# Graph attention in two layers: the last weighted sum with a bank of its own ahead of two x1 transposes, and four smaller moves

**Trace summary.** How to read it: one execution, slowest core, us unless ns; L and a number is a source line. 1 busy time by engine, 2 the same in 40 slices (tenths; PEclk the granted TensorE clock), 3 DMA queues, 4 the chain that set the end, 5 groups by cost and what they waited for, 6 DMA issues and landing times.

```text
span 239.0 us, 7320 instructions; the slowest of 8 cores (236.1 to 239.0 us)
## 1 busy us (share of the span) xinstructions
PE 205.2 (86%) x3010; PEld 178.7 (75%) x3010; DVE 199.1 (83%) x473; ACT 182.0 (76%) x283; POOL 47.3 (20%) x77
## 2 busy tenths in 40 slices
PE   8698999999879999979989999699999979899000
PEld 8355779898559999979857887577789979899000
DVE  2789898967989989999988799975799899897860
ACT  2679699767469999988898896456599999786260
POOL 2313565424600000000043344713000000000000
PEclk9979999999999999999999999979999999999755
DMA  5999204103980000202000000020200000000023
GB/s 135 264 313 342 98 3 125 51 4 110 326 266 7 3 3 3 90 3 90 4 1 3 0 3 0 0 90 1 90 3 0 7 0 3 3 4 5 0 94 90
DMA packets 7522, 15.76 MB, mean 66 GB/s; under 512 B 795, under 2 KB 3132, under 8 KB 7228
## 3 DMA queue, kind: packets, MB, share of 16 engines
q1 hardware_dynamic: 7068, 14.98, 20.1%
q10 hardware_dynamic: 416, 0.27, 0.4%
HBM read 13.15 MB, written 2.10 MB: 64 GB/s over the span
## 4 chain that ended last, share of the span: by engine, by line
DVE 31%; ACT 26%; PE 12%; issue 10%; DVEq 8%; ACTq 4%; DMA 3%; POOLq 2%; POOL 2%; SPq 0%
ACT alpha L829 11%; PE ps L1049 5%; DVE weights L1480 5%; DMA x_cols<-in_xT_halves 3%; DVE alpha L1267 2%; DVE gated_lo L1295 2%; DVE weights L1475 2%; DVE edge L1240 2%; ACT edge L650 2%; PE ps L1160 2%; PE ps L1076 1%; ACTq L705 1%; DVE prod_full L1485 1%; DVE weights L1344 1%; ACT ps L622 1%
## 5 line engine op out<-in xcount | busy, mean ns | idle before, releaser
L1160 PE MATMUL ps<-step_rhs,weights 128*128 128x130 f16 x1024 | 82.6, 219 | 4.1 <-DVE weights L1480 4.0
L1160 PEld LDWEIGHTS ps<-step_rhs,weights 128*128 128x128 f16 x1024 | 63.4, 97 | 5.3 <-DVE weights L1480 2.9
L1164 PE MATMUL ps<-edge_rhs,edge 128*128 128x65 f16 x768 | 67.3, 193 | 0.0
L829 ACT ACTIVATE alpha<-weights,dst_steep 128x1024 bf16<-128x1024 f32 x58 | 62.3, 1136 | 3.4 <-DVE weights L1480 2.8
L1164 PEld LDWEIGHTS ps<-edge_rhs,edge 128*128 128x128 f16 x768 | 58.8, 97 | 0.0
L1049 PE MATMUL ps<-x_parts,weights 128*128 128x256 f16 x384 | 46.2, 279 | 2.0 <-DVE weights L1344 1.1
L1049 PEld LDWEIGHTS ps<-x_parts,weights 128*128 128x128 f16 x384 | 37.6, 100 | 7.6 <-issue 1.4
L1480 DVE TENSOR_TENSOR weights<-alpha,edge 128x1024 f16<-128x1024 bf16 x58 | 38.3, 685 | 1.2 <-ACT alpha L829 0.9
L526 POOL TENSOR_TENSOR values<-alpha,values 128x896 f16<-128x896 f32 (+6 forms) x14 | 16.5, 1180 | 82.5 <-ACT alpha L638 70.1
L1006 PE MATMUL ps<-cols_hi,gated_hi 128*128 128x512 f16 (+3 forms) x44 | 11.0, 333 | 3.3 <-ACT gated_hi L666 2.0
L1267 DVE TENSOR_TENSOR alpha<-alpha,ps 128x896 f32<-128x896 f32 (+7 forms) x15 | 10.8, 718 | 3.0 <-ACT ps L622 3.0
(11 more groups left out here) (201 smaller groups left out, 381.0 us busy)
## 6 DMA issues: line engine op xcount, KB each, us to landing
adj_cols<-in_adjT SPq DMA_DIRECT2D x9, 512.0 KB, 7.7
adj_cols<-in_adjT_halves SPq DMA_DIRECT2D x6, 512.0 KB, 12.3
x_cols<-in_xT_halves SPq DMA_DIRECT2D x4, 512.0 KB, 5.4
x_rows<-in_x_tiles SPq DMA_DIRECT2D x2, 1024.0 KB, 10.6
out<-prod_leak SPq DMA_DIRECT2D x2, 512.0 KB, 3.3
out<-x_rows SPq DMA_DIRECT2D x3, 256.0 KB, 2.3
adj_cols<-in_adjT_halves SPq DMA_DIRECT2D x2, 256.0 KB, 10.6
W_ext<-in_W SPq DMA_DIRECT2D x1, 256.0 KB, 13.2
```

Of the source, the lines that this page charges most:

```text
L829: nc.scalar.activation(above[:, k % RING, :], src_all[:, h, :], ACT.Relu, bias=dst_steep[:, t, h:h + 1], scale=STEEP).then_inc(above_ready, 1)
L1160: last = nc.tensor.matmul(bank[:, at:at + 2 * F1], step[:, n % STEPS, own], step_rhs[:, part, j, h, :], start=(h >= 1 and i % 3 == 0 and j ...
L1164: last = nc.tensor.matmul(bank[:, at + F1:at + 2 * F1], edge[:, j, own], edge_rhs[:, part, j, h, :], start=False, stop=(j == RT - 1 and pa ...
```

**Old kernel.**

| what | value |
|---|---|
| time, median of 3 runs | 240.06 us (239.92 to 241.4) |
| time of the profiled execution | 240.79 us |
| its span, slowest core (others 236.1 to 238.9) | 239.0 us |
| PE busy | 205.2 us (86%), x3010 |
| DVE busy | 199.1 us (83%), x473 |
| ACT busy | 182.0 us (76%), x283 |
| POOL busy | 47.3 us (20%), x77 |
| chain that ended last | DVE 31%, ACT 26%, PE 12%, issue 10%, DVEq 8% |

**Reference program.**

```python
# x: (16, 1024, 256) float32, adj: (16, 1024, 1024) int32 with values 0 and 1, symmetric, diagonal set
# layer 0
e0 = leaky(einsum('bid,bjd->bij', h * a0, h))           # leaky: x >= 0 ? x : 0.2 x
alpha = where(adj == 1, e0, -max)                       # e1, e2, e3 for adj == 2, 3, 4
x1 = layernorm(x + einsum('bij,bjd->bid', sigmoid(alpha), h) + bias)
# layer 1: H = 4 heads, F = 64
Wh = (x1 @ W).reshape(B, N, H, F)
e = leaky_relu(e_src[:, :, None, :] + e_dst[:, None, :, :], 0.2)   # e_src, e_dst: Wh times a_src, a_dst
alpha = softmax(where(A > 0, e, -1e9), axis=2)
Hout = elu(einsum('bijh,bjhf->bihf', alpha, Wh))
out = layernorm(x1 + Hout)
```

**Change tried.**

1. TensorE, second batch: `add_up(7)` runs right behind `add_up(6)`, ahead of `turn_x1(2)` and `turn_x1(3)`. Its bank is 3 (in both batches) in place of 7, so it waits for `leaked` of tile 7 and no longer for sum 5 to be taken.
2. ScalarE, second batch: the exponential of the first batch's output (`finish_last(0)`) stands behind `squash` of t = 4, where it stood behind that of t = 3; VectorE waits for it ("begin") and uses it inside `take_sum(0)`, behind the statistics of x1 tile 0. By the branches of the loop, ScalarE's `check_adj(0)`, which a batch other than the last ran at t = 4, is no longer reached.
3. Head 2 of the closing batch: `grow_late` (8 relu and 8 exponentials on ScalarE, each scaled by a tile's reciprocal) is gone. VectorE multiplies by the reciprocal, does the relu and the sum as for heads 0 and 1; ScalarE does one exponential (`grow_closing`).
4. The low half of the next x is made in two operations of half the size, at steps 23 and 26 of the heads, in place of one at step 23.
5. Close: VectorE normalises output tiles 4, 5 and 6, ScalarE only tile 7 of the upper half, and the flag is copied ahead of `invert_roots(1)`.

```diff
--- before.py
+++ after.py
@@ -30,7 +30,7 @@
 
 
 CLOSING_STORES = 4
-BY_VECTOR = ((0,), (4, 5))
+BY_VECTOR = ((0,), (4, 5, 6))
 
 
 def stores_counted(batches):
@@ -224,6 +224,9 @@
 
         def score_banks(t):
             return banks(6 if t == 0 else 2 * ((t + 1) % 2), 2)
+
+        def sum_bank(t):
+            return 3 if t == RT - 1 else 6 + t % 2
 
         NODE_ROWS = RT * H
         sd_turned = ps[0:NODE_ROWS, 2, 0:P]
@@ -334,8 +337,6 @@
         closing_divided = sem("closing_divided")
         last_divided = sem("last_divided")
         closing_grown = sem("closing_grown")
-        late_inverted = sem("late_inverted")
-        late_relu = sem("late_relu")
         closing_root = sem("closing_root")
         closing_var = sem("closing_var")
         closing_shift = sem("closing_shift")
@@ -737,9 +738,9 @@
                             far_edge(far)
                     if t == RT - 1:
                         high_alpha(b, t)
-                    if t == 3:
+                    if t == 4:
                         finish_last(0)
-                    elif t == 2:
+                    if t in (2, 3):
                         pass
                     elif closing(b):
                         if t in (5, 6):
@@ -792,18 +793,6 @@
                     if t + 4 < RT:
                         x1_part(t + 4)
                 high_rows()
-
-
-                def grow_late():
-                    act.wait_ge(late_inverted, 1)
-                    for t in range(RT):
-                        last = nc.scalar.activation(closing_out[:, t, H - 2, :], attended[:, t, H - 2, 0:F], ACT.Relu,
-                                                    scale=inv_sum[:, t, H - 2:H - 1])
-                    last.then_inc(late_relu, 1)
-                    for t in range(RT):
-                        last = nc.scalar.activation(closing_exp[:, t, H - 2, :], attended[:, t, H - 2, 0:F], ACT.Exp,
-                                                    scale=inv_sum[:, t, H - 2:H - 1])
-                    last.then_inc(closing_grown, 1)
 
 
                 def grow_closing(h):
@@ -864,7 +853,7 @@
                     if h in (1, 2) and t == 3:
                         prepare_next(1 + h)
                 if closing(b):
-                    grow_late()
+                    grow_closing(H - 2)
                     grow_closing(H - 1)
                 prepare_next(1)
 
@@ -887,7 +876,8 @@
                 normalise_closing(0, range(1, RT // 4))
                 take_roots(1)
                 normalise_closing(0, range(RT // 4, RT // 2))
-                normalise_closing(1, range(3 * RT // 4, RT))
+                normalise_closing(1, (RT - 1,))
+                act.wait_ge(closing_low_ready, 4)
                 act.drain()
                 act.dma_start(out[B - 1].rearrange("(t p) d -> p t d", p=P)[:, 3 * RT // 4:RT, :], x_rows[:, 3 * RT // 4:RT, :]
                               ).then_inc(stored, 16)
@@ -1033,10 +1023,12 @@
                 def add_up(t):
                     pe.wait_ge(masked, b * RT + t + 1)
                     if t == 0 and later(b):
-                        pe.wait_ge(x_split, b)
-                    if t >= 2:
+                        pe.wait_ge(x_split, 2 * b)
+                    if t == RT - 1:
+                        pe.wait_ge(leaked, b * RT + RT - 1)
+                    elif t >= 2:
                         pe.wait_ge(sum_taken, b * RT + t - 1)
-                    total = ps[:, 6 + t % 2, 0:D]
+                    total = ps[:, sum_bank(t), 0:D]
                     if b == 0 and t == 0:
                         terms = [(j, w, 0) for j in range(RT) for w in range(2)] + [(j, 0, 1) for j in range(RT)]
                     else:
@@ -1091,9 +1083,11 @@
                             square_norms()
                         turn_x1(0)
                         turn_x1(1)
-                    if s == 2 and later(b) or s >= 3:
+                    if s == 2 and later(b) or s >= 3 and not (s == RT + 1 and later(b)):
                         add_up(s - 2)
                     if s == RT:
+                        if later(b):
+                            add_up(RT - 1)
                         turn_x1(2)
                         turn_x1(3)
                 for t in range(RT):
@@ -1350,18 +1344,23 @@
                     if t == 0:
                         dve.wait_ge(x_rows_in, b * 16 + 16)
                     dve.wait_ge(summed, b * RT + t + 1)
-                    nc.vector.scalar_tensor_tensor(x1_rows[:, t, :], ps[:, 6 + t % 2, 0:D], 0.5, x_rows[:, t, :],
+                    nc.vector.scalar_tensor_tensor(x1_rows[:, t, :], ps[:, sum_bank(t), 0:D], 0.5, x_rows[:, t, :],
                                                    ALU.mult, ALU.add).then_inc(sum_taken, 1)
 
 
                 def take_sum(t):
                     if b == 0 or t == RT - 1:
                         free_sum(t)
-                    add_last(t)
+                    if t:
+                        add_last(t)
                     if t + 1 < RT:
                         finish_last(("relu", t + 1))
                     dve.drain()
                     nc.vector.bn_stats(stats[:, t, :], x1_rows[:, t, :])
+                    if t == 0:
+                        finish_last(("begin", 0))
+                        add_last(0)
+                        dve.drain()
                     stats_last(t)
                     dve.drain()
                     nc.vector.bn_aggr(moments[:, t, :], stats[:, t, :]).then_inc(var_ready, 1)
@@ -1420,8 +1419,6 @@
                         finish_last(("least", 0))
                     if s == RT:
                         nc.vector.memset(values[:, :, :, F:F1], 1.0).then_inc(ones_set, 1)
-                    if s == 3:
-                        finish_last(("begin", 0))
                     if 0 <= s - 3:
                         take_sum(s - 3)
                     if 0 <= s - 4:
@@ -1514,9 +1511,10 @@
                                                    edge_rhs[:, :, :, h, :].rearrange("p k t f -> p (k t) f"), -1.0, None, ALU.mult)
 
 
-                def split_next_x():
-                    dve.wait_ge(next_x_high, 2 * (b + 1))
-                    nc.vector.tensor_tensor(x_parts[:, 1], x_rows[:], x_parts[:, 0], ALU.subtract).then_inc(x_split, 1)
+                def split_next_x(half):
+                    cut = slice(half * RT // 2, (half + 1) * RT // 2)
+                    dve.wait_ge(next_x_high, 2 * b + half + 1)
+                    nc.vector.tensor_tensor(x_parts[:, 1, cut], x_rows[:, cut], x_parts[:, 0, cut], ALU.subtract).then_inc(x_split, 1)
 
 
                 def take_head(h):
@@ -1577,8 +1575,8 @@
                     if h + 1 < H and t == 7:
                         dve.drain()
                         negate_leak(h + 1).then_inc(rhs_ready, 1)
-                    if b + 1 < B and h == 2 and t == 7:
-                        split_next_x()
+                    if b + 1 < B and n in (2 * RT + 7, 3 * RT + 2):
+                        split_next_x(n // (3 * RT))
                     if h >= 1 and t == 4:
                         take_head(h - 1)
                     if h >= 1 and t == 5:
@@ -1588,8 +1586,13 @@
                     if closing(b) and h == 2 and t == 6:
                         add_closing(0)
                 if closing(b):
+                    dve.drain()
+                    nc.vector.tensor_tensor(attended[:, :, H - 2, 0:F], attended[:, :, H - 2, 0:F],
+                                            inv_sum[:, :, H - 2:H - 1].to_broadcast([P, RT, F]), ALU.mult).then_inc(closing_divided, 1)
                     add_closing(1)
-                    finish_late()
+                    relu_closing(H - 2)
+                    dve.drain()
+                    add_closing(H - 2)
                     dve.drain()
                     for t in range(RT):
                         nc.vector.bn_stats(closing_stats[:, t, 0, :], x_rows[:, t, 0:(H - 1) * F])
@@ -1606,7 +1609,7 @@
                 dve.drain()
                 last = nc.vector.reciprocal(inv_sum[:, :, h], inv_sum[:, :, h])
                 if closing(b) and h == H - 2:
-                    last.then_inc(late_inverted, 1)
+                    pass
                 elif h == H - 1 and not closing(b):
                     last.then_inc(inverted, 1)
                 else:
@@ -1664,15 +1667,6 @@
                 nc.vector.scalar_tensor_tensor(own, closing_exp[:, :, h, :], 1.0, own, ALU.min, ALU.add)
 
 
-            def finish_late():
-                own = closing_out[:, :, H - 2, :]
-                dve.wait_ge(late_relu, 1)
-                nc.vector.tensor_tensor(own, own, x1_by_head[:, :, H - 2, :], ALU.add)
-                dve.wait_ge(closing_grown, H - 1)
-                dve.drain()
-                nc.vector.scalar_tensor_tensor(own, closing_exp[:, :, H - 2, :], 1.0, own, ALU.min, ALU.add)
-
-
             def finish_closing(h):
                 own = closing_out[:, :, h, :]
                 dve.drain()
@@ -1715,14 +1709,14 @@
```

(4 more changed lines are left out.)

**After the run.** Faster: a run takes 0.62% less time than it did.

The changed kernel took 239.13 us in the median of 7 runs, the kernel before 240.41 us in the median of 7 on the same chip. The ratio is 0.9938, with a 95% interval of 0.9919 to 0.9958: 1.5 us faster (1.0 to 1.9), 0.6%, where 3.1 us had been forecast. The median takes in one execution of the changed kernel of 253.17 us, in which two cores ran about 15 us longer at a lower granted clock; the ratio leaves it out. The profiled execution took 238.49 us, and its longest span is 235.5 us.

A forecast was written before the change was run, and what follows sets the result against it. VectorE and TensorE were taken to bind by turns, their program order making the waits. Savings of 1.4 + 0.7 + 0.6 + 0.4 = 3.1 us took 240.06 to 236.9 us, range 235.7 to 239.6.

The forecast's parts named there:

- the exponential: Value stage, second batch: moved behind the scores of t = 4, it frees VectorE about 0.8 us, less an extra drain; counted 0.7.
- the close: End of the kernel: ScalarE's last tile of 0.49 us goes to VectorE, saving 0.4 us.
- the last sum: End of layer 0, second batch: following sum 6 at once in its own bank, it spares VectorE's wait, 1.4 us.
- head 2: Closing batch: done on VectorE, its sum skips 16 small ScalarE operations; statistics end 0.6 us earlier, capped by TensorE's head 3.
- the strongest way to end slower: Value stage: TensorE idles, its clock falls, heads begin slow while VectorE pays for head 2; 3.1 us lost, about 240.9 us.
- the split of x: Next x's halves, made during the heads: splitting them only smooths the steps, 0 to 0.3 us.

**Why the prediction was wrong in its size.**

It summed four savings to 3.1 us (240.06 to 236.9, more exactly 236.96), and 1.5 us (1.0 to 1.9) were measured. The direction was right. Two of the four terms, the exponential and the close, could not be found in the time; two, the last sum and head 2, stood about as forecast; and two effects were not in the sum at all.

**The last sum, forecast at 1.4 us: size right, mechanism half right. It is the main cause of the measured gain.** Put into the kernel before alone, the early last sum with a bank of its own made it 1.35 us faster (239.44 us, ratio 0.9944). The prediction gave as the reason that VectorE waits 1.36 us for that sum. That wait was only on cores whose clock had fallen: in the profile of before, TensorE stood idle for 2.22 us on all 8 cores, then ran the 24 matmuls of the last sum in 2.78 us on 3 cores (the high level, 2.4 GHz) and in 4.1 to 4.5 us on 5 (partly at 1.2 GHz). The granted clock from 152 to 161 us was 0.81 on each of the 5 and 1.00 on each of the 3. On the 3, VectorE took the last sum at once behind the normalisation ahead of it, and 3.6 us lay between sums 6 and 7 both before and after. So the part removes a fall of the clock, not a wait of every core. That its price still came out is in part luck: the 5 cores were also the 5 slowest, with spans of 238.2 to 239.0 us against 236.1 to 237.5, and 1.3 to 1.45 us less on each would leave the longest at about 237.6 (an estimate from these spans). With all other parts of the change in place it shows too: a kernel with the early sum and one normalisation moved took 238.27 us, the changed kernel with the sum put back 240.26 on the same chip, and that normalisation is worth 0.36 us of the 2.0 in the traces. With the sum early, no core showed the fall in the profiles of nine kernels (72 cores), though TensorE still stands idle for 1.49 and 1.00 us a little later: the strongest way to end slower that the prediction named, a fall of the clock in the value stage, did not come. The Trainium skill's page "TensorE: Matmul & The Clock Gate", Part 1, puts the granted clock down to how busy TensorE has been recently. The traces agree in so far as the last sum ran at a fallen clock only with that idle time ahead of it (4.45 us before, 2.78 after); the same 2.22 us left 3 cores at the high level, and what decides between the cores no run here shows.

**The exponential, forecast at 0.7 us: nothing in the stretch where it was to act. This is the step that failed.** It had been argued that VectorE waits 0.8 us less for the scores of t = 4 and that all behind it moves up. The first half is true: the wait fell from 1.47 to 0.65 us. But VectorE's stretch from taking sum 0 to taking sum 6 stayed at 22.1 us on all 8 cores, and it is 22.1 us too with the exponential put back. (The time says less: that kernel had the ratio 0.9937 to before on another chip, against 0.9938, and two idle times of VectorE, 0.7 us in sum, that the changed kernel has not.) In the changed order VectorE's normalisation of x1 tile 0 starts together with an operation of GpSimd. The two engines on the slowest core of the changed kernel, GpSimd first:

```profile
140.61 0.92 POOL L527 TENSOR_TENSOR values<-alpha,values 128x384 f16<-128x384 f32 x1 [2.02 <-ACT alpha L639]
```

```profile
140.60 1.07 DVE L1372 TENSOR_SCALAR x_rows<-x_rows,moments,rstd 128x256 f32<-128x256 f32 x1
141.60 0.55 DVE L1338 TENSOR_TENSOR weights<-ps,edge 128x768 f16<-128x768 f16 x1
```

The normalisation (the row of 1.07 us) ends 0.14 us behind GpSimd's operation and takes 1.06 to 1.07 us on every one of the 8 cores, 0.38 before. In the kernel before it started 0.79 us behind the same operation of GpSimd, when that was nearly done. The delay is 0.69 us; with the extra drain it is the whole gain. Issued ahead of sum 1's statistics, when GpSimd stands idle, the same operation took 0.41 us and the stretch fell to 21.8 us on all 8 cores; the next normalisation then met GpSimd's next operation and took 0.71. Not every operation pays: one of VectorE's statistics that ran wholly inside GpSimd's 0.67 us operation took its usual 0.41 us. The Trainium skill's page "SBUF — State Buffer", section "SBUF: two separate sides", has a rule for this: GpSimd and a VectorE operation that runs in a two-port mode (`tensor_scalar` can), or that has two inputs in SBUF, hold a shared pair of ports exclusively, and the one that comes second is blocked until the other's instruction is done. The traces agree: the normalisation, a `tensor_scalar`, ends 0.14 to 0.15 us behind GpSimd's operation both times, 0.69 us late where it started together with it and 0.33 us late where it met a shorter one 0.11 us behind its start. The prediction moved ScalarE's work and did not ask what GpSimd, which ScalarE feeds, would then run beside.

**Head 2 on VectorE, forecast at 0.6 us: right.** From the taking of head 2 to that of head 3 it is 9.3 us after and 9.9 before, and 9.9 again with head 2 back on ScalarE, which cost 0.6 to 0.8 us of time (ratio 0.9962, against 0.9939 and 0.9928 of the two kernels on the same chip that keep it on VectorE). Before, VectorE waited 0.29 and 1.29 us for ScalarE there; these waits are gone, and a multiply of 0.69 us and a drain have come in.

**The close, forecast at 0.4 us: nothing that can be measured.** With the whole close put back the ratio is 0.9939, the same as with it. In the traces the stretch from the last reciprocal to the end of the span went from 8.25 to 7.97 us in the mean of 8 cores, but among the cores of one kernel it scatters by 0.6 to 1.3 us.

**Not in the sum: 0.65 us gained.** Two idle times of VectorE of 0.43 and 0.45 us, which the profile gives no cause for, stand in the program before and not in the changed one. They account for two stretches that are shorter on all 8 cores: 48.19 to 47.88 us from the first batch's peaks to the second batch's first edge, and 11.5 to 11.2 us from head 1 to head 2 of the second batch. With the early sum alone both idle times are there, so it is not the sum that removed them. Of all parts put back one at a time only the exponential brought two back. Whether its move removes them, or only shifts what comes behind it, was not tested. The prediction had left the split of x at 0 to 0.3 us, and that is zero: with one piece again the stretch stays at 47.8.

**Not in the sum: about 0.6 us lost outside the span.** Time above the longest span was 1.73 to 1.91 us in every execution of the kernel before, 1.78 to 1.83 with the early sum alone, and 2.38 in the mean for the changed kernel. Put back one at a time, the sum, the exponential, the split, head 2 and the close leave it at 2.17 to 2.47 in the mean. The part or the combination that brings it, and the mechanism, were not found.

Together: 1.35 us for the early sum (0.9 to 1.8), and 0.75 us for all else (0.3 to 1.2; ratio 0.9969 with the sum put back). The 0.75 come near to what the traces give: 0.6 for head 2 and 0.65 for the two idle times, less about 0.6 outside the span. That is 2.1 us on one chip; the whole change measured 1.5 (1.0 to 1.9) on another, and near copies of it 1.4 to 1.8 on two more. What makes this difference was not found; the stretch ahead of the first sum, which differs by 0.5 to 3.4 us among the cores of one profile and which the change leaves alone, also has its say in which core is the slowest.

**What to carry to other kernels.**

Compare the cores before a wait is priced from the slowest one: if the same idle time is followed by a full-speed stretch on some cores and a slow one on others, the change removes a fall of the clock, and its gain shows only as far as the time is made by the slowest core. When an operation is moved so that a waiting engine runs earlier, look up what GpSimd runs at the new moments: here a VectorE normalisation that started beside a GpSimd operation took 1.07 and 0.71 us in place of 0.38, while statistics beside one kept their time. The profile shows this as a longer operation and not as idle time, so a list of waits does not name GpSimd. And check time minus span before and after: half a microsecond gained in the trace was lost outside it here.

**What the runs showed of the hardware that was not expected.**

The same 2.22 us of idle time of TensorE led to a fall of the granted clock on 5 of 8 cores in the profile of before and on 2 of 8 in that of the changed kernel with the last sum put back. Idle times of 1.49 and 1.00 us, 1.98 us apart, led to one on none of 72.

VectorE has idle times of 0.42 to 0.45 us that wait for nothing, at the same instruction on all 8 cores of a profile, and they move with the program: two in the kernel before (this one in the first batch),

```profile
68.19 0.70 DVE L1495 TENSOR_TENSOR edge_rhs<-values,exp_leak 128x520 f16<-128x520 f32 x1 [0.43 <-issue]
```

none in the changed kernel, and two in the changed kernel with the exponential put back, one of them at an instruction that had none before. So a kernel can win or lose 0.3 us or more for each at an instruction that the change does not touch. Their cause stays open.
